# Layers L1 to L3 with the two groups half a round apart, gates by tanh, columns laid side by side

**Profile.** How to read it: one execution, slowest core, us unless ns; L and a number is a source line. 1 busy time by engine, 2 the same in 40 slices (tenths; PEclk the granted TensorE clock), 3 DMA queues, 4 the chain that set the end, 5 groups by cost and what they waited for, 6 DMA issues and landing times. The chain is left out here.

```text
span 2475.5 us, 38617 instructions
## 1 busy us (share of the span) xinstructions
PE 1775.6 (72%) x10972; PEld 1520.1 (61%) x10972; DVE 1784.0 (72%) x9258; ACT 846.2 (34%) x2692; POOL 223.0 (9%) x273
## 2 busy tenths in 40 slices
PE   6888888899999810000040477798989899898987
PEld 6888887888888710000040366587868777787766
DVE  6888888888888899999999676536455454636364
ACT  2333333344444320100010155253534444353534
POOL 0000000000000034233220021101000000101010
PEclk9999999999999955555575698899999999999999
DMA  0000000000000010000000021000000000000000
GB/s 30 1 1 1 2 1 1 1 2 1 2 2 1 1 57 1 0 0 1 0 1 1 9 68 42 26 1 17 0 17 17 0 17 0 17 0 17 0 8 8
DMA packets 23004, 23.14 MB, mean 9 GB/s; under 512 B 1584, under 2 KB 19664, under 8 KB 22736
## 3 DMA queue, kind: packets, MB, share of 16 engines
q1 hardware_dynamic: 20304, 13.15, 1.7%
q0 software_dynamic: 2560, 8.39, 1.1%
HBM read 13.15 MB, written 8.39 MB: 9 GB/s over the span
## 5 line engine op out<-in xcount | busy, mean ns | idle before, releaser
L279 PE MATMUL bank<-const 128*128 128x128 f32 x2404 | 376.5, 284 | 2.5 <-PEq L153 2.5
L279 PEld LDWEIGHTS bank<-const 128*128 128x128 f32 x2404 | 311.7, 193 | 2.6 <-issue 2.5
L1544 ACT ACTIVATE gate<-bank,gbias 128x128 f32<-128x128 f32 (+3 forms) x576 | 208.6, 433 | 180.7 <-PE bank L1499 134.0
L308 PE MATMUL bank<-R,A 128*128 128x128 f32 x1278 | 185.9, 276 | 1.3 <-DVE A L490 0.4
L718 DVE RECIPROCAL rec<-q 128x22 f32<-128x22 f32 (+1 forms) x762 | 177.2, 274 | 6.9 <-DVE q L722 0.7
L1485 PE MATMUL bank<-hcur,WihT 128*128 128x128 f32 (+2 forms) x768 | 182.1, 399 | 0.0
L308 PEld LDWEIGHTS bank<-R,A 128*128 128x128 f32 x1278 | 162.7, 192 | 3.9 <-DVE A L490 3.9
L722 DVE SCALAR_TENSOR_TENSOR q<-rec,nb,q 128x22 f32<-128x22 f32 (+1 forms) x762 | 164.0, 252 | 0.0
L1485 PEld LDWEIGHTS bank<-hcur,WihT 128*128 128x128 f32 x768 | 151.9, 200 | 18.8
L316 PEld LDWEIGHTS bank<-zr,uc 128*128 128x128 f32 x766 | 104.2, 188 | 94.8 <-DVE uc L405 94.1
L908 PE MATMUL bank<-tq,const 128*128 128x1 f32 x2 | 0.6, 362 | 222.3 <-DVEq L988 222.3
(11 more groups left out here) (411 smaller groups left out, 3938.4 us busy)
## 6 DMA issues: line engine op xcount, KB each, us to landing
xnext<-in_x SPq DMA_DIRECT2D x16, 256.0 KB, 3.2
x_scratch<-x1out POOLq DMA_DIRECT2D x16, 256.0 KB, 3.4
xin<-x_scratch SPq DMA_DIRECT2D x16, 256.0 KB, 2.7
out<-yout POOLq DMA_DIRECT2D x16, 256.0 KB, 2.8
const<-in_consts SPq DMA_DIRECT2D x1, 1497.5 KB, 6.2
adjN<-in_adj SPq DMA_DIRECT2D x1, 256.0 KB, 6.4
wqkv<-in_L_gnn_Wqkv SPq DMA_DIRECT2D x1, 192.0 KB, 5.7
W<-in_L_gnn_W SPq DMA_DIRECT2D x2, 64.0 KB, 2.3
```

The costliest lines, as they stand in the source:

```text
L279: mm(banks[7][:, 0, 0:P], ones, ident1, start=True, stop=True)
L308: last = mm(pZ[:, u, 0:PC], A[:, t, u * P:(u + 1) * P], R[:, t, 0:PC], start=(t == tiles[0]), stop=(t == tiles[-1]))
L1544: A_(gate[g][k][:, 0:width_], fl(banks[4 * g + k])[:, 0:width_], ACT.Tanh if k == G_ else ACT.Sigmoid, bias=gbias[:, (p - 1) * GATES + k:( ...
```

**Old kernel.**

- time, median of 3 runs: 2478.47 us
- profiled execution, its own time: 2477.64 us
- its span: 2475.5 us
- TensorE matmul busy: 1775.6 us (72%)
- VectorE busy: 1784.0 us (72%)
- ScalarE busy: 846.2 us (34%)
- GpSimd busy: 223.0 us (9%)

**Reference program.**

```python
def _lstm_last(Wih, Whh, bih, bhh, xs):          # xs [windows, p, 128]; gates i, f, g, o
    def step(carry, x_t):
        h, c = carry
        g = x_t @ Wih.T + h @ Whh.T + (bih + bhh)
        i, f, gg, o = jnp.split(g, 4, axis=-1)
        c = sigmoid(f) * c + sigmoid(i) * jnp.tanh(gg)
        h = sigmoid(o) * jnp.tanh(c)
        return ((h, c), None)
    ...
# x: [32, 256, 128] float32, adj: [256, 256]
x = layernorm(x + L0(x))                          # attention, with adj as the mask
# L1: U holds the eigenvectors of adj's normalised Laplacian
x = layernorm(x + U @ (relu((U.T @ x) @ W1 + b1) @ W2 + b2))
# L2: h = x @ W + b_lin; scores = (h @ h.T) * adj, zeros set to -1e16
x = layernorm(x + softmax(scores) @ h + b)
# L3: two graph convolutions, then an LSTM over windows of p = 1, 2, 3, 4 nodes
h = relu(adj @ (x @ Wg0 + bg0)); h = relu(adj @ (h @ Wg1 + bg1))
for p in (1, 2, 3, 4):
    h[:, p-1::p] = _lstm_last(Wih[p-1], Whh[p-1], ..., windows of h)   # whole windows only
x = layernorm(x + h)
```

**Change tried.** The engine loops of the last stage are written out as a sequence of `half(l, il, f, jf, tl)`: group `l` does its LSTM of round `il`, while group `f` ends round `tl` (last layernorm and store) and does the front of round `jf`; the next half swaps them. Each engine's order within a half is one fixed list. Sigmoid becomes tanh of half the argument: hidden and cell state are kept doubled, and weights and biases are scaled to match. For p of 3 and 4 and j over 0, GpSimd copies the input columns into contiguous tiles (`laid`). The warm-up products of this stage are gone, and the square root of the third layernorm has semaphores of its own.

```diff
+                    A_(dst, banks[1 + n % 4][:, :, :].rearrange("p t (s c) -> p (t s) c", s=2), ACT.Copy,
+                       scale=1.0 if n == 0 else 0.5).then_inc(w_c, 1)
...
-                A_(gbias[:, :], banks[6][:, 0, 0:16], ACT.Copy)
+                for k in range(GATES):
+                    A_(gbias[:, k::GATES], banks[6][:, 0, k:16:GATES], ACT.Copy, scale=1.0 if k == G_ else 0.5)
...
+        STEPS_L = [(p, j) for p in range(1, SKIPS + 1) for j in range(p)]
+        NL = len(STEPS_L)
+        LAID = [n for n, (p, j) in enumerate(STEPS_L) if p >= 3 and j]
+        laid = {n: per_group(f"laid{n}", [P, PB * (N // STEPS_L[n][0])]) for n in LAID}
...
+            def rank_of(it, g):
+                return None if it is None else it * G + g
...
+                    def lay(n):
+                        if l is None:
+                            return
+                        p, j = STEPS_L[n]
+                        if j == 1:
+                            pool.wait_ge(S["hnew"], nl * NL + n - 1)
+                        cols, one = nth(l, p, j), ones[:, 0:windows(p)].unsqueeze(1).broadcast_to([P, PB, windows(p)])
+                        nc.gpsimd.tensor_tensor(slots(laid[n][l][:, :], p), cols, one, ALU.mult).then_inc(S["laid"], 1)
+
+                    root3(); store(); root1(); lay(4); lay(5); lay(7); lay(8); lay(9); root2(); stored()
+
+                half(None, None, 0, 0, None)
+                half(0, 0, 1, 0, None)
+                for it in range(ITERS - 1):
+                    half(1, it, 0, it + 1, it)
+                    half(0, it + 1, 1, it + 1, it)
+                half(1, ITERS - 1, 0, None, ITERS - 1)
+                half(None, None, 1, None, ITERS - 1)
...
+                    def to_spectrum():
+                        if jf is None:
+                            return
+                        pe.wait_ge(x1_loaded[f], jf * 16 + 16)
...
+                    def first_w():
+                        if jf is None:
+                            return
+                        pe.wait_ge(S["aggc"], nf + 1)
+                        if tl is not None:
+                            pe.wait_ge(S["z3"], nt + 1)
+                        mm(banks[4 * f + 1][:, :, :], W1[:, :], wide(actT[f]), start=True, stop=True).then_inc(S["h1"], 1)
...
+                    def x_part(n, *ks):
+                        if l is None:
+                            return
+                        p, j = STEPS_L[n]
+                        ahead = gates_of(j - 1)
+                        cols = slots(laid[n][l][:, :], p) if n in LAID else nth(l, p, j)
+                        if n in LAID and I_ in ks:
+                            pe.wait_ge(S["laid"], nl * len(LAID) + (LAID.index(n) + 1))
+                        for k in ks:
+                            if k in ahead:
+                                pe.wait_ge(S["gact"], gate_count(nl, n - 1, ahead.index(k)))
+                            mm(slots(fl(banks[4 * l + k]), p), WihT[:, (p - 1) * GATES + k, :], cols, start=True, stop=False)
+
+                    def h_part(n, *ks):
+                        if l is None:
+                            return
+                        p, j = STEPS_L[n]
+                        if I_ in ks:
                             if n == 0:
-                                after("hc", g)
+                                pe.wait_ge(S["hc"], nl + 1)
                             else:
-                                if j == 0:
-                                    if n > 1:
-                                        pe.wait_ge(S["gact"], gate_count(it, n - 1, g, 2))
-                                    keep_warm(banks[4 * g + F_], 2)
-                                pe.wait_ge(S["hnew"], it * G * NL + (n - 1) * G + g + 1)
-                            for k in gates_of(j):
-                                dst = slots(banks[4 * g + k][:, :, :].rearrange("p t j -> p (t j)"), p)
-                                wk = (p - 1) * GATES + k
-                                if j:
-                                    mm(dst, WhhT[:, wk, :], slots(hid[g][:, :], p), start=False, stop=True).then_inc(S["gates"], 1)
-                                else:
-                                    mm(dst, WihT[:, wk, :], nth(g, p, j), start=True, stop=True).then_inc(S["gates"], 1)
-                    for g in range(G):
-                        pe.wait_ge(S["hnew"], it * G * NL + (NL - 1) * G + g + 1)
-                        for r in range(ROWT):
-                            last = nc.tensor.transpose(flat(banks[4 * g + 1])[:, r, :], hcur[g][:, r // T2, (r % T2) * P:(r % T2 + 1) * P], ident1)
-                        last.then_inc(S["ht"], 1)
+                                pe.wait_ge(S["hnew"], nl * NL + n)
+                        for k in ks:
+                            dst, wk = slots(fl(banks[4 * l + k]), p), (p - 1) * GATES + k
+                            if j:
+                                last = mm(dst, WhhT[:, wk, :], slots(hid[l][:, :], p), start=False, stop=True)
+                            else:
+                                last = mm(dst, WihT[:, wk, :], nth(l, p, j), start=True, stop=True)
+                            last.then_inc(S["gates"], 1)
+
+                    turn_hidden(); to_spectrum(); h_part(0, I_); first_w(); h_part(0, G_, O_); second_w(); from_spectrum()
+                    h_part(1, I_); x_part(2, F_); h_part(1, G_, O_); x_part(2, I_, G_, O_); h_part(2, I_, G_, F_); turn_x2()
+                    h_part(2, O_); project(); h_part(3, I_, G_); scores(0); turn_h(); scores(1); h_part(3, O_)
+                    x_part(4, G_, I_, F_, O_); h_part(4, I_, G_, F_, O_); turn_probs(0); x_part(5, I_, G_, F_); attend(0)
+                    turn_probs(1); x_part(5, O_); h_part(5, I_, G_, F_); attend(1); h_part(5, O_); h_part(6, I_, G_, O_)
+                    x_part(7, F_, I_, G_, O_); h_part(7, I_, G_, F_, O_); x_part(8, I_, G_); turn_x3(); x_part(8, O_, F_)
+                    conv_w0(); h_part(8, I_, G_, F_, O_); conv_a0(); x_part(9, G_, I_); h_part(9, I_, G_); conv_w1()
+                    x_part(9, F_); h_part(9, F_); x_part(9, O_); h_part(9, O_); conv_a1()
...
+                    def gates(n, *ks):
+                        if l is None:
+                            return
+                        p, j = STEPS_L[n]
                         width_ = PB * windows(p)
...
+                        for k in ks:
+                            act.wait_ge(S["gates"], gate_count(nl, n, gates_of(j).index(k)))
+                            A_(gate[l][k][:, 0:width_], fl(banks[4 * l + k])[:, 0:width_], ACT.Tanh,
+                               bias=gbias[:, (p - 1) * GATES + k:(p - 1) * GATES + k + 1],
+                               scale=1.0 if k == G_ else 0.5).then_inc(S["gact"], 1)
+
+                    def tangent(n):
+                        if l is None:
+                            return
+                        width_ = PB * windows(STEPS_L[n][0])
+                        act.wait_ge(S["cnew"], nl * NL + n + 1)
+                        A_(ctan[l][:, 0:width_], cell[l][:, 0:width_], ACT.Tanh, scale=0.5).then_inc(S["ctanh"], 1)
+
+                    keep_spectrum(); gates(0, I_); relu_h1(); gates(0, G_, O_); tangent(0); gates(1, I_, G_, O_); tangent(1)
+                    gates(2, I_, G_, F_); keep_x2(); gates(2, O_); tangent(2); keep_h(); gates(3, I_, G_); keep_hn()
+                    gates(3, O_); tangent(3); exps(0); gates(4, I_, G_, F_); keep_probs(0); exps(1); gates(4, O_); tangent(4)
+                    keep_probs(1); gates(5, I_, G_, F_, O_); tangent(5); gates(6, I_, G_, O_); tangent(6)
+                    gates(7, I_, G_, F_, O_); keep_x3(); tangent(7); gates(8, I_, G_, F_, O_); tangent(8); relu_g1()
+                    gates(9, I_, G_, F_, O_); tangent(9); relu_g3()
...
+                        v.scalar_tensor_tensor(zt[f][:, :, :], flat(banks[4 * f + 1]), 0.5, x1out[f][:, :, :], ALU.mult, ALU.add).then_inc(S["z3"], 1)
...
+                    def i_times_g(n):
+                        if l is None:
+                            return
+                        gi, gg, gf, cl = lanes(n)
+                        dve.wait_ge(S["gact"], gate_count(nl, n, 1))
+                        made[n] = ch[0].mark(v.scalar_tensor_tensor(gi, gi, 1.0, gg, ALU.add, ALU.mult))
+
+                    def f_times_c(n):
+                        if l is None:
+                            return
+                        gi, gg, gf, cl = lanes(n)
+                        dve.wait_ge(S["gact"], gate_count(nl, n, 2))
+                        made[n] = ch[0].mark(v.scalar_tensor_tensor(cl, gf, 1.0, cl, ALU.add, ALU.mult))
+
+                    def new_cell(n):
+                        if l is None:
+                            return
+                        gi, gg, gf, cl = lanes(n)
+                        if STEPS_L[n][1] == 0:
+                            dve.wait_ge(S["gact"], gate_count(nl, n, 1))
```

(243 more changed lines are left out.)

230 lines of the change are left out of this document (101 added, 129 removed).

**Predicted.** TensorE was taken to bound the stage. A first front of 45 us, fifteen halves of 46, a last LSTM of 37 and a tail of 5 make 777 against 921, 144 less: 2335 us, between 2285 and 2410.

**After the run.** The edit saved 5.8% of the run time.

The changed kernel takes 2333.47 us (median of 4 runs, 2332.87 to 2334.96) against 2478.02 us: a ratio of 0.9417, with a 95% interval of 0.9401 to 0.9433, or 144.6 us less. The profiled execution took 2332.87 us, its span is 2331.2 us.

The account below looks back on a forecast made before the run.

Parts of the forecast that it names:

- TensorE bounds the stage, and its 18.6 us of warm-up products a round only fill waits.: Last stage: a steady round of 112.50 us is bound by TensorE, busy 103.28; 18.6 of it is warm-up products filling waits.
- TensorE's work is 38 to 41 us a half, and a half takes 46.: Last stage: TensorE keeps 76.6 us for both groups, 38 to 41 a half; imperfectly overlapped, a half takes 46 us.
- The first front takes 45 us, the last LSTM 37 and the tail 5.: Ends of the last stage: a first front of 45 us, a last LSTM of 37 and a tail of 5.
- slower case: Last stage: merged orders expose both chains' waits without clock-holding warm-up products; 58 us a half, 2512 in all, chance 0.05.
- Laid columns save 8.1 us a round of TensorE's work.: Last stage's input products, columns side by side: four-skip steps save about 5.5 us a round, three-skip steps about 2.6.
- With tanh for every gate the table loads vanish.: ScalarE, last stage: neither the gates' table load of 1.28 us nor the load back for the front remains.
- Nothing for writing the rounds out.: Last stage: writing the rounds out in place of engine loops was given no time in the forecast.

**Why the prediction was right, and which of its terms were not.**

The main cause of the 144.6 us is the half round between the two groups. With the groups in lock step, each step done for both side by side, but the other parts of the change in place (tanh gates, laid columns) and the warm-up products kept, so that the clock stayed at 0.98, the kernel took 2423.6 us; the changed kernel takes 2333.5. So 90 us come from the half round, with the fixed order of each engine that makes it and the warm-up products that it makes needless; by estimate some 10 of them are clock that lock step still lost in its front. Without warm-up products lock step took 2452.8 us, and the half round is worth 119. The other 55 us are tanh and the laid columns, which lock step had as well.

The forecast was 2335 us, and 2333.47 was measured. Its steps:

- *TensorE bounds the stage, and its 18.6 us of warm-up products a round only fill waits.* Right in the main, and it matters that they fill waits and are not simply in the way: taken out of the kernel before alone, they made it slower, 2508.6 us. Most of its front then took 45.5 us in place of 40.4, as the granted clock there fell from 1.00 to 0.77; only in the rest of the round, 70.2 us in place of 72.1, had some of them stood in the way. Between the other group's work the waits are filled by useful products: in a steady half TensorE is busy 40.81 of 44.50 us, at a clock of 1.00 with no warm-up product.
- *TensorE's work is 38 to 41 us a half, and a half takes 46.* Measured 40.8 and 44.54. The fifteen halves came out 24 us shorter than forecast (666 for 690 us).
- *The first front takes 45 us, the last LSTM 37 and the tail 5.* Mis-sized: 59.7 us for the front and 49.8 for the other two, 22.5 us too little. In the front one group alone leaves TensorE waiting, and no warm-up product is there to hold the clock: 0.63 was granted, and a graph convolution's four products with the adjacency took 3.78 us against 1.99 in a steady half. The front's products add up to 34.2 us there, the same ones in a steady half to 20.7, so by estimate 13 of its 14.7 us are clock. The prediction named the loss of the warm-up products only in its slower case, for all halves. At the end the tail is the larger miss: the last LSTM took 39.3 us, at a clock of 0.87, and the tail 10.5, with 0.7 us of TensorE's work in it. It is a layernorm and a store that is issued 4.5 us before the span ends. The errors of the halves and of the ends cancel, 776 us for the stage against 777 forecast; the closeness of the total is partly luck.
- *Laid columns save 8.1 us a round of TensorE's work.* Over-sized as time. With strided columns put back into the changed kernel it took 2370.7 us: 37 us over 16 halves, 2.3 us a half or 4.6 a round. About a third of the stage's chain is VectorE's and ScalarE's work, and there a product can be longer at no cost: at the second four-skip step the four laid products, 1.12 us, run beside that chain, and the strided ones, 1.82 us, stand on it.
- *With tanh for every gate the table loads vanish.* Right: the trace of before has 14 loads between 1600 and 2400 us, two a round, and the changed kernel's none from 1620 to 2320 us. But the term was named for the smaller half of its worth. In lock step two loads a round were 2.6 us. With the halves merged, sigmoid gates stand between the exps of the other group, four loads a half, and with sigmoid put back the kernel took 2432.9 us, 99 us more. That is 9 us more than lock step took with tanh, laid columns and warm-up products, so without tanh the half round would have paid little; how little is open, as lock step with sigmoid and laid columns was not run. The Trainium skill, "ScalarE: Activation LUTs", section "Table sets: the hidden batching unit", lists tanh in the set of exp, and sigmoid in another that has tanh as well; the trace agrees, with no load in a half of tanh and exp and four of 1283 ns in one of sigmoid and exp. The Trainium skill, "ScalarE: Activation LUTs", section "What ACT_TABLE_LOAD costs", puts about 1380 ns of drain beside the 1283; by that four loads would be an estimated 10.7 us a half, and the measured half grew by 6.7, so here the measurement decides.
- *Nothing for writing the rounds out.* Right: written out, the kernel before took 2478.6 us, ratio 0.9997 (0.9987 to 1.0006).
- *Slower, if the merged fixed orders expose the waits of both chains, with halves of 58 us.* They did not: TensorE's idle time in a round fell from 9.2 to 7.4 us. Its longest wait in a half is 1.5 us, at the first four-skip step, for the columns that the three-skip LSTM writes back. (The 955 us that the prediction gives for this case is 957 by its own terms.)

The parts do not add up: columns and tanh together gave 55 us in lock step, and taking them out of the changed kernel one at a time cost 37 and 99.

**What to carry to other kernels.**

When two groups run in lock step, they wait at the same places; warm-up products there are a sign of it, and dropping them alone can cost time through the clock (here 30 us). Shift one group so that its other kind of stage fills the waits, and check first that the merged order does not put functions of two activation tables next to each other (here 99 us). The ends of such a pipeline run one group alone: count the products there at the lower clock (here 0.63 in the first front), and the tail with its last store.

**What the runs showed of the hardware that was not expected.**

- Granted clock and idle time: TensorE kept a clock of 1.00 in halves with 3.7 of 44.5 us idle; one half of thirteen had 0.96 and was 1.3 us longer, and with strided columns the halves took 46.4 us at 1.00 and 47.2 at 0.96. It was granted 0.78 in the front of lock step without warm-up products (a stretch with 25.8 of 38.2 us busy), and 0.63 in the first front of the change (36.9 of 59.7 us), a mean of stretches at 1.2 and at 2.4 GHz.
- A load of an activation table is seen as 1.28 us with no more than 0.02 us to the activation behind it, yet four of them made a half 6.7 us longer: behind the waits that they cost TensorE its products took longer (2.01 us for 1.13), and the half shows a clock of 0.93.
- Four products with columns four apart took 1.82 us on the chain of the changed kernel with strided columns, and 1.12 us from the laid tile. In the kernel before, one record (half a product) took 387 ns with 256 columns two apart and 379 with contiguous ones; 395 and 308 with 170 columns three apart; 404 and 276 with 128 columns four apart.
